# Two weight loads of a decoder block issued from ScalarE's queue in place of SyncE's

**Profile.** How to read it: one execution, slowest core, us unless ns; L and a number is a source line. 1 busy time by engine, 2 the same in 40 slices (tenths; PEclk the granted TensorE clock), 3 DMA queues, 4 the chain that set the end, 5 groups by cost and what they waited for, 6 DMA issues and landing times.

```text
span 52.5 us, 1023 instructions; the slowest of 8 cores (50.2 to 52.5 us)
## 1 busy us (share of the span) xinstructions
PE 43.4 (83%) x378; PEld 32.0 (61%) x378; DVE 29.5 (56%) x85; ACT 23.6 (45%) x53; POOL 14.7 (28%) x33
## 2 busy tenths in 40 slices
PE   3999179999799999999999990989899999996000
PEld 3979068884396877677345370746597679994000
DVE  0009403689948836738189999132375978863420
ACT  4604003774741223161799991052019989660000
POOL 5709700024000139979200000000035490000400
PEclk9999999999999999999999999999999999999999
DMA  0497799899899973159999999999895000000002
GB/s 0 125 82 173 276 378 327 269 286 312 284 308 253 186 136 74 30 56 141 103 136 102 129 156 188 162 150 156 162 203 106 9 0 0 0 12 0 0 10 77
DMA packets 4743, 7.30 MB, mean 139 GB/s; under 512 B 309, under 2 KB 3106, under 8 KB 4610
## 3 DMA queue, kind: packets, MB, share of 16 engines
q0 software_dynamic: 2336, 2.88, 39.4%
q1 hardware_dynamic: 2402, 4.35, 29.6%
HBM read 10.00 MB, written 0.11 MB: 193 GB/s over the span
## 4 chain that ended last, share of the span: by engine, by line
PE 48%; issue 17%; DMA 11%; DVE 10%; POOL 4%; ACT 3%; POOLq 1%; SPq 1%; DVEq 0%
PE bank L698 13%; DMA wk<-in_w_k 11%; PE bank L867 8%; PE bank L814 5%; PE bank L882 5%; POOL xs L324 4%; PE bank L910 3%; PE bank L762 2%; PE bank L778 2%; PE bank L768 2%; PE bank L893 1%; PE bank L793 1%; POOLq L68 1%; PE bank L861 1%; DVE yo L560 1%
## 5 line engine op out<-in xcount | busy, mean ns | idle before, releaser
L284 POOL TENSOR_TENSOR rstds<-var_eps,neg_half 112x1 f32<-112x1 f32 x4 | 2.3, 568 | 25.2 <-DVE var_eps L555 19.3
L601 DVE TENSOR_TENSOR pr<-ex,bound 125x448 f32<-125x448 f32 (+1 forms) x8 | 6.3, 853 | 1.7 <-ACT ex L403 1.7
L403 ACT ACTIVATE ex<-bank,shift_col 125x448 f32<-125x448 f32 (+1 forms) x8 | 5.9, 823 | 0.4 <-PE bank L861 0.3
L867 PE MATMUL bank<-qz,kT 64*125 64x448 f32 x20 | 4.4, 565 | 0.0
L882 PE MATMUL bank<-pr,va 125*32 125x112 f32 x96 | 3.2, 263 | 1.4 <-issue 1.4
L882 PEld LDWEIGHTS bank<-pr,va 125*32 125x32 f32 x96 | 2.2, 109 | 3.1 <-issue 2.5
L289 POOL DMA_DIRECT2D wu<-in_w_up x2 | 2.1, 1030 | 6.1 <-DMA cc<-in_ctx_cols 5.2
L718 PE MATMUL bank<-zeros 128*128 128x128 bf16 x26 | 3.0, 313 | 0.9 <-POOL zeros L267 0.9
L460 ACT ACTIVATE hr<-bank 128x336 bf16<-128x336 f32 x8 | 3.3, 450 | 0.6 <-PE bank L698 0.6
L486 DVE TENSOR_SCALAR x_b<-fst 128x112 f32<-128x112 f32 x2 | 1.2, 638 | 3.9 <-DMA fst<-in_first 3.9
L698 PE MATMUL bank<-xsT,wu 128*128 128x112 bf16 x48 | 3.3, 212 | 0.0
(11 more groups left out here) (139 smaller groups left out, 95.0 us busy)
## 6 DMA issues: line engine op xcount, KB each, us to landing
wu<-in_w_up POOLq DMA_DIRECT2D x1, 1056.0 KB, 13.4
wd<-in_w_down POOLq DMA_DIRECT2D x1, 1024.0 KB, 18.2
wk<-in_w_k SPq DMA_DIRECT2D x3, 256.0 KB, 5.8
wq<-in_w_q SPq DMA_DIRECT2D x2, 256.0 KB, 7.5
wv<-in_w_v SPq DMA_DIRECT2D x1, 512.0 KB, 7.1
wo<-in_w_o SPq DMA_DIRECT2D x2, 256.0 KB, 9.4
sd<-in_sh_down SPq DMA_DIRECT2D x1, 384.0 KB, 13.7
wdl<-in_w_down_last POOLq DMA_DIRECT2D x1, 384.0 KB, 19.7
```

The lines of the kernel that those rows point to most:

```text
L284: nc.gpsimd.tensor_tensor(rstds[m][:, :], var_eps[m][:, :], neg_half[0:S, :], ALU.pow).then_inc(n_rs[m], 1)
L403: nc.scalar.activation(dst, scores, ACT.Exp, bias=shift_col[0:KP, :], scale=0.25).then_inc(b_exp, 1)
L601: nc.vector.tensor_tensor(pr[u][:, halves].rearrange("p n h s -> p (n h) s"), ex[u][:, halves].rearrange("p n h s -> p (n h) s"), limit, A ...
L867: last = nc.tensor.matmul(bank[score_at[u] + half][0:KP, 0:W], kT[rows, t, kt * KP:(kt + 1) * KP], qz[rows, t, :, :], start=True, stop=True)
```

**Timings so far.**

| what | value |
|---|---|
| time, median of 3 runs | 54.78 us (54.45 to 54.87) |
| the profiled execution's own time | 54.31 us |
| its span on the slowest core (others 50.2 us and more) | 52.5 us |
| TensorE busy | 43.4 us, 83% of the span |
| VectorE, ScalarE, GpSimd busy | 29.5, 23.6, 14.7 us |
| the chain that ended last, by engine | PE 48%, issue 17%, DMA 11%, DVE 10% |
| the DMA part of that chain | `wk<-in_w_k`, 11% |

**Reference program.**

```python
# x: (8, 112, 256); Wq: (256, 256); Wk, Wv: (2, 256, 256); H = 16 heads of D = 16
q  = x + x @ Wq.T + bq
ks = x[None] + einsum('bnc,kdc->kbnd', x, Wk) + bk      # two sets of keys
vs = x[None] + einsum('bnc,kdc->kbnd', x, Wv) + bv
q, ks = silu(q) + 0.5, silu(ks) + 0.5                   # by heads
q, ks = q / norm(q), ks / norm(ks)
state = prod over k of (ks[k].T @ vs[k])                # a 16 x 16 state for each head
x = layernorm(x + layernorm(q @ state) @ Wo.T + bo)
# then: cross attention with a mask, layernorm; top-2 of 8 experts and a shared one, layernorm
```

**Modification.** The loads of `wk[:, 1]` and of `wq` are taken out of SyncE's list and become the first two instructions of ScalarE's. Bytes, targets and semaphores are the same.

```diff
@@ block.sync
             sp.dma_start(fst[:, :], first).then_inc(l_first, 16)
             sp.dma_start(wk[:, 0], w_k[:, 0]).then_inc(l_k[0], 16)
 
-            sp.dma_start(wk[:, 1], w_k[:, 1]).then_inc(l_k[1], 16)
-            sp.dma_start(wq[:, :, :], w_q).then_inc(l_q, 16)
             sp.dma_start(wv[:, :, :, :], w_v).then_inc(l_v, 16)
             sp.dma_start(cc[:, :, :], ctx_cols).then_inc(l_ctx, 16)
@@ block.scalar
+            act.dma_start(wk[:, 1], w_k[:, 1]).then_inc(l_k[1], 16)
+            act.dma_start(wq[:, :, :], w_q).then_inc(l_q, 16)
             act.wait_ge(c_ones, 1)
             nc.scalar.activation(unused[:, :], one_col[:, :], ACT.Tanh)
```

**Estimate beforehand.** Only the landing of the first key weights, which TensorE awaits, was taken to set the pace; moved loads and ScalarE issues counted nothing, fuller engines gained 0.1 us, giving 54.7 us, range 53.9 to 55.5.

**Outcome.** New time over old: 1.0515, so slower.

The changed kernel took 57.0 us (56.68 to 57.38, 4 runs) against 54.62 us for the kernel before (53.96 to 54.87) in the same comparison: a ratio of 1.0515, with a 95% interval of 1.0323 to 1.0708. It is slower by 5%, outside the predicted range.

What follows compares the result with a forecast made beforehand.

Steps and rivals of the forecast that it cites:

- The moved loads are not waited for, so their earlier landing gives nothing.: Start, TensorE: second key weights land at about 7.45 us, before use; no wait for query weights shows; gain nothing by itself.
- The two issues on ScalarE are free.: ScalarE start: about 0.47 us per issue; table load ends near 3.0 us, ahead of bias work at 3.91 us.
- The DMA engines are not full, so a second queue mostly fills holes, and the first key weights land when they did.: Start, DMA engines: idle 3.9 to 4.4 us, 0.58 busy 5.4 to 5.9 us; net about zero, gain 0.1 us.
- At worst the loads are served in the order of issue, the first key weights become third and land 0.65 us later.: Start, slower side: first key weights land when the second do now, giving 55.4 us; slower by over 1%: 0.30.
- A late load costs its lateness.: Start, TensorE: unstated assumption; the slower case turned first key weights landing 0.65 us later into 55.4 us.

**Why the prediction was wrong.**

The main cause: the two loads on ScalarE's queue were served beside and ahead of the two loads that TensorE waits for, so these came late; TensorE stood idle behind its dummy products, and then ran the three products at the lower level of its clock, 1.2 GHz. On the slowest cores of the two profiled executions the first key product starts 1.40 us later (8.24 against 6.84 us) and the products then take 2.05 us longer (5.36 against 3.31 us), at 635 ns for an instruction that took 379. The time went from 54.62 to 57.0 us. With 20 more dummy products in the gap, the same late loads and 379 ns on every core, the changed kernel took 54.59 us.

How the loss divides: the change cost 5.15%, and with 46 dummies on both sides it still costs 1.9%, which are the late loads themselves; the other 3.2 points, about three fifths, are the slow TensorE. In the profiled executions the value product of the latest core started at 10.9 us before, at 13.8 us after, and at 11.4 us after with 46 dummies, so there it is 2.4 of 2.9 us. By the intervals of the three ratios the share of the slow TensorE can be as little as two fifths (an estimate); finer it can't be told.

Point by point:

- *The moved loads are not waited for, so their earlier landing gives nothing.* Right for the slowest core, where the second key weights now landed at 6.2 us, 4 us ahead of their use. It was read on that core alone: in the kernel before, TensorE waited for the second key weights on cores 0, 3 and 4, for 1.10, 1.02 and 0.46 us. These waits are gone after the change, and the gain went under in the loss.
- *The two issues on ScalarE are free.* Right: the table load ran from 1.66 to 2.94 us and the bias work waited for the first load, not for it.
- *The DMA engines are not full, so a second queue mostly fills holes, and the first key weights land when they did.* This is the step that failed. The holes, which half of the cores had, were filled (on the slowest core 197 GB/s from 3.9 to 4.4 us in place of none), but not by enough: from 0.7 to 5.9 us the mean of the eight cores rose from 149 to 179 GB/s, about 160 KB, with 512 KB put in competition. The Trainium skill, "DMA: Bandwidth & Descriptors", section "Issuing engines are not separate DMA queues", says that loads from different engines run on the same 16 DMA engines and interleave, and that issuing from several saves only the issue time. The traces agree: the first load landed at 4.0 to 6.0 us on the eight cores in place of 3.2 to 3.9, and the first key product started at 6.1 to 8.2 us in place of 5.3 to 6.8.
- *At worst the loads are served in the order of issue, the first key weights become third and land 0.65 us later.* The mechanism was right and was priced too low. With no second queue and the second key weights issued ahead of the first load, the kernel took 56.97 us, as slow as the change. The place in line was miscounted: the query weights leave at 1.15 us too, ahead of the first key weights at 1.18, so the first key weights become fourth. On the slowest core of the kernel before the fourth load landed at 8.13 us; in the changed kernel the first key weights landed at 8.19, 1.40 us later than before and not 0.65. With the second key weights alone moved, the first landed at 7.1 us at the latest. The price came from one core, too: on the eight cores of the kernel before the second key weights landed 0.7 to 2.6 us behind the first. And the prediction never asked about the first load, though TensorE had only 0.10 us between the end of the dummies (3.83 us) and its landing.
- *A late load costs its lateness.* This was assumed without a word, and it is the other step that failed: it left out what TensorE does when it stands idle. In the kernel before, with 12 dummies in place of 26 and no key weights later than before, the products took over 500 ns on all eight cores, and on the latest core the value product started at 13.0 us in place of 10.9. The clock's first rise to 2.4 GHz is recorded at 7.7 to 12.8 us with 12 dummies, at 4.7 to 6.3 us with 26 and at 3.7 to 5.4 us with 46. So 26 dummies end at 3.8 us, before the rise: a load that is late leaves TensorE idle at 1.2 GHz and puts the rise off, on the slowest core of the changed kernel to 12.4 us; on two other cores the clock rose at 4.0 to 4.2 us and fell back at 7.4 to 7.6 us. The Trainium skill, "TensorE: Matmul & The Clock Gate", section "What's actually happening", says that "the default state is throttled, and activity releases the throttle"; the traces agree, as with 46 dummies and the loads unmoved the dummies take 314 ns each at first and 220 ns from 3.6 to 5.3 us on, by core.

Shown are the order of service as the cause of the late loads and the idle TensorE as a cause of the slow products. Which of the two waits starts the slow stretch differs from kernel to kernel: with the loads issued just 0.17 us later on ScalarE, the first load was nearly on time (3.2 to 4.3 us), the first key weights were not (products from 6.3 to 8.1 us), and six cores had slow products; its four runs scatter from 54.57 to 59.06 us.

**What to carry to other kernels.**

A load that is moved to an idle queue and off the critical path can still lengthen it: ask what it is served beside, and keep the first loads that an engine waits for alone at the head, in the order of need, whichever engine issues them. Where dummy products bridge the start, see in the trace when the first load lands on every core and when the dummies end; a change that moves the first past the second can cost twice, the wait and the slow products after it. The duration of one instruction of one shape, before and after, shows this at once; the column of the granted clock does not, where it shows 1.00 ahead of its first record. And read a wait on all eight cores: the one that sets the pace on the slowest core may be another on the next.

**What the runs showed of the hardware that was not expected.**

- The column of the granted clock reads 1.00 until the trace's first record of the clock, whatever the level. On core 4 of the changed kernel that record is the rise at 12.42 us, and products ahead of it take 635 ns, behind it 379; the dummies at 314 ns stand under 1.00 as well.
- The length of an idle stretch does not foretell the slow one. In the changed kernel core 1 waited 0.20 us for the first load and its clock rose at 5.63 us; it then waited 1.85 us for the first key weights (5.92 to 7.77 us), stayed at 2.4 GHz, and its products took 379 ns; core 0 waited 0.94 and 0.53 us, both ahead of its first rise at 12.21 us, and its products took 634 ns. Why core 5 fell back at 7.4 us after a wait of 1.28 us, and core 1 did not after 1.85, stays open.
- ScalarE issues loads that stand behind a table load and a tanh in its program while that table load still runs: at 0.90 and 1.31 us, with the table load from 0.73 to 2.01 us (seen with the two loads written behind the tanh).
- A head start of 0.17 us for one load changed which of the next is late, in one traced execution each: with both queues starting at 0.73 us the first load landed at 4.0 to 6.0 us, with ScalarE's at 0.90 us it landed at 3.2 to 4.3 us.
